# A graph layer's edge stage: destination buckets of 128 against fixed tiles of 128 edges with groups of 64 nodes

**Profiler page.** One profiled execution on the slowest core, in us unless ns is written; L12 is line 12 of the kernel. 1 busy time (PEld: TensorE's weight loads), 2 busy tenths in 40 slices (PEclk: granted clock), 3 DMA queues, 4 the chain that ended last, 5 costly groups with the idle time before them and its releaser, 6 DMA issues.

```text
span 1797.7 us, 24593 instructions
## 1 busy us (share of the span) xinstructions
PE 1548.0 (86%) x4154; PEld 691.1 (38%) x4155; DVE 946.3 (53%) x2064; ACT 707.1 (39%) x1784; POOL 867.1 (48%) x890
## 2 busy tenths in 40 slices
PE   1788899777788978778897988889999999999995
PEld 0223345312333532223353223335675555555552
DVE  7677674466666446666643777664562222222224
ACT  2555564244555424445542555553101222222220
POOL 5777770377777027767711777770023122122104
PEclk9999999899999989999999999999999999999998
DMA  6676671466666146656623776661551999999995
GB/s 218 198 209 182 180 208 52 147 178 180 173 178 179 59 140 180 178 163 179 180 76 116 208 209 180 181 175 57 198 183 36 331 360 355 358 365 356 352 323 183
DMA packets 170255, 358.05 MB, mean 199 GB/s; under 512 B 19256, under 2 KB 90079, under 8 KB 169432
## 3 DMA queue, kind: packets, MB, share of 16 engines
q0 software_dynamic: 61600, 198.80, 38.8%
q1 hardware_dynamic: 108600, 158.72, 24.8%
HBM read 319.64 MB, written 37.80 MB: 199 GB/s over the span
## 4 chain that ended last, share of the span: by engine, by line
PE 52%; DMA 19%; issue 12%; POOL 8%; DVE 5%; ACT 2%; POOLq 1%; ACTq 0%; DVEq 0%; SPq 0%
DMA flight<-x_rows,cur 17%; PE ps L1335 12%; PE ps L1194 10%; PE ps L1276 8%; PE ps L1347 6%; POOL flight L561 6%; PE ps L1227 6%; PE ps L1304 4%; DVE flight L912 3%; PE ps L1329 2%; PE ps L1219 1%; DMA flight<-expert_rows,slotx 1%; PE ps L1341 1%; ACT cur L661 1%; PE ps L1323 1%
## 5 line engine op out<-in xcount | busy, mean ns | idle before, releaser
L561 POOL DMA_INDIRECT flight<-x_rows,cur x672 | 729.5, 1086 | 439.3 <-issue 399.6
L1194 PE MATMUL ps<-flight,mixed 128*128 128x512 f32 x1344 | 719.0, 637 | 172.4 <-ACT cur L661 165.6
L660 ACT ACTIVATE flight<-flight 128x512 f32<-128x512 f32 x672 | 423.0, 629 | 489.8 <-DVE flight L912 485.2
L912 DVE SCALAR_TENSOR_TENSOR flight<-rows,wT,flight 128x512 f32<-128x512 f32 x672 | 500.4, 745 | 0.0
L1194 PEld LDWEIGHTS ps<-flight,mixed 128*128 128x128 f32 x1344 | 217.1, 191 | 654.2 <-issue 648.2
L911 DVE TENSOR_SCALAR mixed<-lane,dloc 128x128 f32<-128x128 f32 x672 | 223.7, 333 | 320.3 <-DMA flight<-x_rows,cur 317.4
L1335 PE MATMUL ps<-w,turned 128*128 128x512 f32 x512 | 230.4, 593 | 0.0
L1227 PE MATMUL ps<-turned,w1s 128*128 (+2 forms) x512 | 140.5, 426 | 0.0
L1276 PE MATMUL ps<-w2s,hidden_ 128*128 128x512 f32 x320 | 138.4, 593 | 1.4 <-ACT hidden_ L716 1.4
L1094 DVE TENSOR_TENSOR turned<-turned,ps 128x256 f32<-128x256 f32 x64 | 26.9, 420 | 207.8 <-ACT turned L745 207.8
L596 POOL COPY icur<-tokT 128x1 int32 (+1 forms) x64 | 11.6, 182 | 243.5 <-PE ps L1329 240.6
(11 more groups left out here) (210 smaller groups left out, 959.0 us busy)
## 6 DMA issues: line engine op xcount, KB each, us to landing
w<-in_L_ffn_w SPq DMA_DIRECT2D x128, 512.0 KB, 6.8
w2e<-in_L_ffn_w SPq DMA_DIRECT2D x64, 512.0 KB, 8.5
expert_rows<-turned SPq DMA_DIRECT2D x64, 256.0 KB, 8.4
flight<-x_rows,cur POOLq DMA_INDIRECT x672, 3.6
x_rows<-hin SPq DMA_DIRECT2D x40, 256.0 KB, 2.0
expert_rows<-zeros_h SPq DMA_DIRECT2D x1, 4864.0 KB, 20.7
w1s<-in_L_gnn_W SPq DMA_DIRECT2D x4, 1024.0 KB, 4.9
w2s<-in_L_gnn_W SPq DMA_DIRECT2D x4, 1024.0 KB, 6.0
```

Of the source, the lines that this page charges most:

```text
L561: pool.indirect_dma_start(ring[:, k, :], None, xb_dram, bass.IndirectOffsetOnAxis(ap=cur[:, k:k + 1], axis=0)).then_inc(s_g[k], 16)
L660: nc.scalar.activation(ring[:, k, :], ring[:, k, :], ACT.Relu).then_inc(s_m, 1)
L912: V.scalar_tensor_tensor(ring[:, k, :], web[:, :], wT[:, bass.ds(t, 1)], ring[:, k, :], ALU.mult, ALU.add).then_inc(s_y, 1)
L1194: T.matmul(ps[:, bass.ds(bank, 1), :], oneh[:, k, :], ring[:, k, :], start=False, stop=False, skip_group_check=True).then_inc(s_free, 1)
```

**Timings so far.**

- runs: 1808.03, 1814.13, 1822.41 us
- the profiled execution, span: 1797.7 us
- TensorE busy: 1548.0 us (86%)
- VectorE busy: 946.3 us (53%)
- GpSimd busy: 867.1 us (48%)
- ScalarE busy: 707.1 us (39%)
- chain that ended last: PE 52%, DMA 19%, issue 12%, GpSimd 8%, VectorE 5%

**Task.**

```python
def _gine_layer(x, src, dst, edge_attr, eps, We, be, W1, b1, gamma, beta, W2, b2):
    e = edge_attr @ We + be
    m = jax.nn.relu(x[src] + e)
    agg = jax.ops.segment_sum(m, dst, num_segments=x.shape[0])
    h = ((1.0 + eps) * x + agg) @ W1 + b1
    mu = jnp.mean(h, axis=0)
    var = jnp.mean(jnp.square(h - mu), axis=0)
    h = (h - mu) * jax.lax.rsqrt(var + BN_EPS) * gamma + beta
    h = jax.nn.relu(h)
    return jax.nn.relu(h @ W2 + b2)
...
x = x + gnn(_layernorm(x))      # 4 layers
x = x + ffn(_layernorm(x))      # 64 experts, top 2, and a shared one
```

**Modification.** A tile is now 128 consecutive edges, 157 in a layer, and its place alone says which nodes it may have: tile r belongs to the group of 64 nodes number r // 8, and the first two and last two tiles of a group also to the group before or behind. Such a tile is multiplied twice, each time with 64 columns of its one-hot matrix, into the lower or upper 64 partitions of a bank. The tiles are taken in an order that alternates the two groups of a bucket. A count of edges outside their tile's groups guards a general path that is left out below; VectorE makes the one-hot matrix of the next tile ahead of its gather. Four banks hold aggregates in turn, four the dense work: a bucket is read three tiles after its last one, turned, and the first product of each pair of buckets runs between later tiles. The layers are written out, semaphore values are constants, indices are read from the table without a copy, and the setup turns three planes (source, destination, weight) of the edges as they lie, with layer normalization in two halves.

```diff
+H = P // 2
+ET = -(-E // P)
+NW = 2 * NT
+def windows(r):
+    w, i = divmod(r, 8)
+    if i < 2 and w > 0:
+        return [w - 1, w]
+    if i >= 6 and w < NW - 1:
+        return [w, w + 1]
+    return [w]
+SEQ = [r for b in range(NT) for i in range(8) for r in (16 * b + i, 16 * b + 8 + i) if r < ET]
+FIRST_OF = [min(q for q in range(ET) if w in windows(SEQ[q])) for w in range(NW)]
+LAST_OF = [max(q for q in range(ET) if w in windows(SEQ[q])) for w in range(NW)]
+DONE = [max(LAST_OF[2 * b], LAST_OF[2 * b + 1]) for b in range(NT)]
+EVAC = [min(DONE[b] + 3, ET - 1) for b in range(NT)]
+ACC = 4
+MISC = ACC
+NG = HB
+def turn_at(b):
+    return EVAC[b] + 2
+def product_at(g, c):
+    return EVAC[2 * g + 1] + 7 + 3 * c
+TAIL = stats_at(NG - 1, KC - 1) + 1 - ET
 # gpsimd
-            with pool.Fori(0, L) as l:
-                hold(pool, s_st, (l + 1) * NT * 16)
-                def gather(t, k):
-                    hold(pool, s_free, l * MT + t + 1)
-                    pool.indirect_dma_start(ring[:, k, :], None, xb_dram,
-                                            bass.IndirectOffsetOnAxis(ap=cur[:, k:k + 1], axis=0)).then_inc(s_g[k], 16)
+            for l in range(L):
+                pool.wait_ge(s_st, (l + 1) * NT * 16)
+                for q in range(ET):
+                    g = l * ET + q
+                    k = g % RING
+                    at_least(pool, s_free, g - RING + 1)
+                    pool.indirect_dma_start(ring[:, k, :], None, xb_dram,
+                                            bass.IndirectOffsetOnAxis(ap=idxT[:, SEQ[q]:SEQ[q] + 1], axis=0)
+                                            ).then_inc(s_g[k], 16)
 # scalar
                     nc.scalar.activation(ring[:, k, :], ring[:, k, :], ACT.Relu).then_inc(s_m, 1)
-                    nc.scalar.copy(cur[:, k:k + 1], idxT[:, bass.ds(t + RING, 1)]).then_inc(s_m, 1)
 # vector
+                def pick(q):
+                    g, n = l * ET + q, H * len(windows(SEQ[q]))
+                    at_least(dve, s_free, g - RING + 1)
+                    V.tensor_scalar(oneh[:, g % RING, 0:n], lane[:, 0:n], dloc[:, SEQ[q]:SEQ[q] + 1], None,
+                                    ALU.is_equal).then_inc(s_y, 1)
+                for q in range(ET + TAIL):
+                    if q < ET:
+                        message(q)
+                    if q + 1 < ET:
+                        pick(q + 1)
+                    for b in range(NT):
+                        if q == EVAC[b]:
+                            dve.wait_ge(s_free, l * ET + DONE[b] + 1)
...
+                            V.scalar_tensor_tensor(hin[:, b, :], xs[:, b, :], epsb[:, l:l + 1], ps[:, b % ACC, :],
+                                                   ALU.mult, ALU.add).then_inc(s_hin, 1)
 # tensor
-                    bank = pe.value_load(bankI[0:1, bass.ds(t, 1)], min_val=0, max_val=HB - 1)
-                    pe.wait_ge(s_m, (l * MT + t + 1) * 2)
-                    T.matmul(ps[:, bass.ds(bank, 1), :], oneh[:, k, :], ring[:, k, :], start=False, stop=False,
-                             skip_group_check=True).then_inc(s_free, 1)
+                    pe.wait_ge(s_m, g + 1)
+                    for w in sorted(windows(r), key=lambda w: w % 2):
+                        a, at = w % 2 * H, (w - windows(r)[0]) * H
+                        last = T.matmul(ps[a:a + H, w // 2 % ACC, :], oneh[:, k, at:at + H], ring[:, k, :],
+                                         start=q == FIRST_OF[w], stop=q == LAST_OF[w], skip_group_check=True)
+                    last.then_inc(s_free, 1)
+                for q in range(ET + TAIL):
+                    if q < ET:
+                        add(q)
+                    for b in range(NT):
+                        if q == turn_at(b):
+                            pe.wait_ge(s_hin, l * NT + b + 1)
+                            freed(fill_of(b))
+                            turn_in(b, MISC + fill_of(b) % ACC).then_inc(s_tr, 1)
+                    for g in range(NG):
+                        for c in range(KC):
+                            if q == product_at(g, c):
...
+                                product(g, c, MISC + fill_of(2 * g, c) % ACC).then_inc(s_tr, 1)
```

More of the change, by code:

```diff
@@ L151, in build @@
         [cmpx] = inside(rows, [(P, (XOVER, NX), F32)])
[L153 to L158, removed]
+        idA, wA, fA, idB, wB, fB = inside(
+            turned, [(P, (2, P), I32), (P, (P,), F32), (P, (2, P), F32),
+                     (ET - P, (2, P), I32), (ET - P, (P,), F32), (ET - P, (2, P), F32)])
         lg, both, run, pos, slotm, oh0 = inside(
@@ L174, in build @@
         vecs = sb("vecs", [P, 3, L, KC])
[L175 to L199, removed]
+        zrow = sb("zrow", [P, NX])
+        idxT = sb("idxT", [P, TC], U32)
+        wT = sb("wT", [P, TC])
+        dT = sb("dT", [P, TC])
+        dloc = sb("dloc", [P, TC])
+        loT = sb("loT", [P, NW, 8])
+        wide = sb("wide", [P, NW, 8])
+        astray = sb("astray", [P, 2, TC])
+        lost = sb("lost", [P, 1])
+        base = sb("base", [P, NT])
+        ovi = sb("ovi", [P, 1], U32)
+        flagI = sb("flagI", [1, 1], I32)
         xs = sb("xs", [P, NT, D])
@@ L263, in build @@
         s_const = sem("constants")
-        s_colid = sem("column_numbers")
         s_zro = sem("zero_bf16")
[L266 to L282, removed]
+        s_hpad = sem("x_pad_cleared")
+        s_epad = sem("edge_pads_set")
+        s_ldx = [sem(f"x_loaded{h}") for h in range(2)]
+        s_xr = sem("residual_loaded")
+        s_ldi = sem("edges_loaded")
+        s_ldp = sem("eps_loaded")
+        s_cast = sem("edges_cast")
+        s_plane = sem("edges_turned")
         s_idx = sem("sources_ready")
-        s_brow = sem("overflow_buckets")
-        s_tab = sem("tile_tables_ready")
+        s_tab = sem("edge_tables_ready")
+        s_lost = sem("astray_counted")
+        s_sum = sem("astray_summed")
+        s_flag = sem("astray_known")
         s_dve = sem("dve_chain")
@@ L312, in build @@
         s_xs = sem("x_relu")
[L313 to L317, removed]
+        s_og = [sem(f"all_gathered{l}") for l in range(L)]
+        s_oi = [sem(f"all_index{l}") for l in range(L)]
+        s_oy = [sem(f"all_summed{l}") for l in range(L)]
+        s_om = [sem(f"all_message{l}") for l in range(L)]
+        s_ou = [sem(f"all_used{l}") for l in range(L)]
+        s_oh = [sem(f"all_aggregate{l}") for l in range(L)]
+        s_ot = [sem(f"all_filled{l}") for l in range(L)]
+        s_or = [sem(f"all_read{l}") for l in range(L)]
+        s_ob = [sem(f"all_stats{l}") for l in range(L)]
+        s_pc = sem("pool_constants")
+        s_fc = sem("ffn_constants")
         s_gw = sem("gate_loaded")
@@ L526, in _ @@
[L526 to L531, removed]
-                pool.wait_ge(s_scat, 64 * (EC // 4))
-            pool.wait_ge(s_rsel, 1)
-            for c in range(NCH):
-                n = min(P, COLS - c * P)
-                pool.indirect_dma_start(ring[0:n, c, :], None, rec_dram,
-                                        bass.IndirectOffsetOnAxis(ap=rowsel[0:n, c:c + 1], axis=0)).then_inc(s_rowg, 16)
@@ L548, in _ @@
-            pool.wait_ge(s_brow, NT * 2 + 1)
-            nc.gpsimd.tensor_scalar(x1, v, float(B_AT), float(-HB), ALU.is_ge, ALU.mult).then_inc(s_brow, 1)
-            pool.wait_ge(s_brow, NT * 2 + 2)
-            nc.gpsimd.tensor_tensor(x1, x1, w, ALU.add).then_inc(s_brow, 1)
-            pool.wait_ge(s_brow, NT * 2 + 3)
-            nc.gpsimd.tensor_copy(bankI[:, OV0[0]:COLS], x1).then_inc(s_brow, 1)
-            needed = [pool.value_load(flagI[0:1, h:h + 1], min_val=0, max_val=HALF_MAX) for h in range(2)]
@@ L580, in _ @@
-            pool.wait_ge(s_const, 13)
+                                    pattern=[[0, 1]], channel_multiplier=-1).then_inc(s_fc, 1)
+            nc.gpsimd.iota(tokid[:, :], [[P, NT]], base=0, channel_multiplier=1).then_inc(s_fc, 1)
+            nc.gpsimd.memset(h1T[:, :, N:NP], 0.0).then_inc(s_fc, 1)
+            pool.wait_ge(s_lbe, 16)
+            for t in range(HB):
+                pool.wait_ge(s_xn0, t + 1)
+                nc.gpsimd.tensor_tensor(hin[:, t, :], xs[:, t, :], beb[:, :], ALU.add).then_inc(s_sgp, 1)
@@ new lines, in _ @@
+            pool.wait_ge(s_idx, 1)
+            for l in range(L):
+                pool.wait_ge(s_st, (l + 1) * NT * 16)
[3 more added lines that the diff above has]
+                    at_least(pool, s_free, g - RING + 1)
+                    pool.indirect_dma_start(ring[:, k, :], None, xb_dram,
+                                            bass.IndirectOffsetOnAxis(ap=idxT[:, SEQ[q]:SEQ[q] + 1], axis=0)
+                                            ).then_inc(s_g[k], 16)
+                if l == 0:
+                    pool.wait_ge(s_flag, 1)
+                    astray_edges = pool.value_load(flagI[0:1, 0:1], min_val=0, max_val=E)
+                with pool.If(astray_edges > 0):
+                    pool.wait_ge(s_free, (l + 1) * ET)
+                    with pool.Fori(0, NT) as b:
```

(184 more changed lines are left out.)

571 lines of the change are left out of this document (220 added, 351 removed).

**Estimate beforehand.** The prediction took GpSimd's gathers to bound each layer; 100 us saved in four layers and 18 us ahead of them gave a forecast of 1,700 us, range 1,640 to 1,790.

**Effect.** The edit saved 7.9% of the run time.

Four runs of the new kernel took 1660.31 to 1664.63 us, median 1661.11; the kernel before, with a fourth run beside the three above, 1808.03 to 1822.41, median 1811.61. The ratio on record is 0.9208 (95% interval 0.9155 to 0.9262); the two medians by themselves give 0.917, 150.5 us less. The kernel before is the less steady of the two: in fourteen runs beside the experiments it took 1769.13 to 1829.05 us. Against the shortest of these the new kernel is still 108.0 us faster.

A forecast was written before the change was run, and what follows sets the result against it.

The forecast's parts named there:

- gathers set the pace at about 1.42 us each: Inside a layer, GpSimd's gathers set the pace: 1.12 us behind 0.30 us of issue, 1.42 us in all.
- straight-line code does not shorten the period: Writing the layers out would not shorten the gather's period much; written-out token scatters still show about 0.30 us of issue.
- 11 gathers, 16 us a layer: In each layer's edge stage, 168 gathers become 157; 11 times 1.42 us, 16 us a layer, come off.
- The stop between the halves, 5 us: Within a layer, the stop between its two halves goes, an estimated 5 us.
- layer 1 gives perhaps 22: Layer 1, whose gathers run faster (157.9 us for 157), gains perhaps 22 us.
- a layer like the second: A layer like layer 2 gains 16 + 5 + 8 = 29 us.
- 100 less four times 8 = 68 us: Four layers were taken to gain 100 us, about 8 us a layer of it behind the last gather.
- 22 us behind the last gather, of which 8 go: Behind a layer's last gather, 22 us of transposes, products and normalization; only the last bucket pair stays, about 8 us go.
- 18 us ahead of the layers: In the first 60 us, fixed tiles need only three planes turned, an estimated 18 us saved.
- neighbouring groups overlap partly: On TensorE, neighbouring groups in different column halves overlap partly, so 233 pairs of passes for 168 leave gathers the limit.
- the way to slower that the prediction named: On TensorE, halves run one after the other: 274 us a layer plus 15 us tail, about 1,840 us; slower 0.12.

**Why the prediction was right, and where its sizes were off.**

The main cause: a layer runs at the pace of GpSimd's gathers, and the new kernel issues 157 in place of 168 and leaves less work behind the last of them. Putting 11 gathers a layer back, with nothing else to do for them, cost 58.7 us; moving all dense work behind the last gather cost 120.8 us. Of the 138.7 us between the two profiled spans, 69.7 are the stretch from first to last gather, 49.5 the part behind it, 13.8 the setup and 6.3 the way from one layer's second product to the next layer's first gather.

- The forecast that gathers set the pace at about 1.42 us each was right: 219.7 us for 156 steps in layer 2 of the new kernel are 1.41 us, 0.3 us of it issue. The price was read from a single gather of 1.12 us, and in that layer of the kernel before gathers took 0.94 to 1.42 us; that this one lay near the new kernel's mean of 1.10 was luck. The forecast that straight-line code does not shorten the period was right as well: the 0.30 us between two gathers is unchanged.
- "11 gathers, 16 us a layer" was right in size: the 44 added gathers cost 58.7 us, 14.7 a layer.
- "The stop between the halves, 5 us" was there too: in the trace of the kernel before, what the gaps between gathers have beyond the usual 0.3 us adds up to 3.0, 2.9, 6.2 and 3.9 us in the four layers, and to 0.5 us at most in the new one. But the 11 gathers and the stop do not make up a layer's gain. Layers 2 and 3 gained some 8 us more than that, layers 1 and 4 some 12 and 8 us less.
- The part left out is that a gather's length hangs on VectorE: where it starts while a message (VectorE's addition of the edge term) is well under way, it is held up to the message's end. In layer 2 of the kernel before, 155 of 168 gathers took more than 0.96 us (1.165 on average, the other 13 0.943); in layer 1 only 57 did (1.151 on average, the other 111 0.946). Why the layers of the kernel before differ so was not tried; that the landings came at another phase is a guess. With one of the message's two SBUF operands moved to PSUM, all gathers of layer 2 took 943 to 959 ns and the kernel 1577.93 us. The new order has nearly the same share of long gathers in every layer (means of 1.09 to 1.10 us), which is why layer 1's stretch gained 5 us here and those of layers 2 and 3 26 to 28. For gathers and end together, "layer 1 gives perhaps 22" was 15.6, and a layer like the second gave 38.7 in place of 29. The forecast for the gathers of all four layers, 100 less four times 8 = 68 us, met the measured 69.7 because these errors cancelled; that was luck.
- "22 us behind the last gather, of which 8 go" was the term that was mis-sized most: from the last gather's start to the second product it is 33 us, and 10.2 to 13.5 us of it went, 49.5 in four layers against 32. With every transpose and product behind the last gather the same part is 50.0 us against 20.0, while the gathers' stretch does not change (219.5 against 219.7 us): the dense work between the tiles is free, so all that moves there is gained.
- "18 us ahead of the layers" was 13.8. The 6.3 us between the layers were not foreseen; whether loops or the semaphore handling made them was not tried.
- The forecast that neighbouring groups overlap partly was too careful: two passes in one half of the columns took 1.07 us, four in both halves 1.08. With both groups put into the same half, twelve passes took 5.36 us, TensorE was busy for 232.9 of 242 us, the gathers waited for it, and the kernel took 1776.29 us. So the way to slower that the prediction named, the halves one after the other, was a real one, but its 1,840 us were too high: it took 0.48 us for a pass from a row of seven, and a longer row shows 0.45. Without the overlap the change would have gained some 35 us of its 150.

The predicted 1,700 us came out 39 us too high. The prediction's terms add up to 118 us; the profiled executions are 138.7 us apart, because the end of the layers gave 17.5 us more than forecast, the way from one layer to the next 6.3 and the gathers 1.7, while the setup gave 4.2 less and the feed-forward took 0.6 more. Another 14 us are that the kernel before was slower in its timed runs (median 1814.13 us when the prediction was made) than in its profiled execution, and 4 us were rounded away.

**What to carry to other kernels.**

Where one engine issues one thing per tile back to back, count the issues and what stands behind the last one; in this kernel TensorE's work between the tiles was free while it was busy for 184 of 222 us, and no longer at 233 of 242. Multiplying a tile a second time into the other half of the columns took no more time than once. When the pacing instruction's length comes in two sizes, lay its starts against the other engines' ends before taking the mean as its price: here an operand moved to PSUM was worth 83 us, more than half as much as the whole change.

**What the runs showed of the hardware that was not expected.**

- A gather issued by GpSimd took 0.943 to 0.959 us in a layer whose messages read one 128x512 tensor from SBUF and one from PSUM, and, in the kernel before and the new one, up to 1.49 us beside messages that read both from SBUF. In layer 2 of the kernel before, the length of 155 gathers was 0.945 us plus the time to the running message's end less 0.12 us, 0.009 us off on average. An estimate from these numbers: what the message holds is needed by the gather about 0.12 us after its start, and a message already running keeps it until the message's end. A message that began less than about 0.1 us before the gather, or after it, mostly did not hold it up.
- With that wait gone from the gathers, the one-hot comparison on VectorE grew from a mean of 266 ns to 326: where it started 0.3 to 0.4 us before a gather's end, the 128x64 form took 0.367 us, and 0.245 where the gather's end was under 0.1 us away.
- The form of the one-hot comparison, with a scalar per partition or with a broadcast tensor, hardly moved the gather's mean: 1.097 and 1.104 us.
- A pair of 128x64 fp32 passes in each half of the columns, four in all, ended 1.08 us after the first began; one pair took 1.07 us.
